# In TensorE's steps the waits for the bank and for constants are written ahead of the wait for the data

## The chip, the cores and the metric

One Trainium2 chip, all 8 of its cores, each running the same program on its own two sequences of a batch of 16. The metric is the device time of one execution in microseconds, that of the slowest core. In the views PE is TensorE's matmuls, PEld its weight loads, DVE VectorE, ACT ScalarE, POOL GpSimd and SP the engine that issues most DMAs; a name with a q behind it is that engine's sequencer. TensorE's clock is shown as the share that was granted.

## The reference

For x of shape (16, 256, 128), an attention block and a feed-forward block, each with a norm before it and another one around its result:

```
x = x + ln(attn(ln(x)));  x = x + ln(ffn(ln(x)))
pattention(x, K, V) = softmax(128**-0.5 * x @ K.T) @ V
attn(x): h = ln(x); q, k, v = pattention(h, K*, V*) for each of three pairs (128 rows each)
         o = causal attention of q, k, v in 16 heads of 8 channels
         x = pattention(o, pK, pV) + x
         x = pattention(ln(x), fK, fV) + x          # fK, fV have 512 rows
ffn(x):  relu(x @ quantize(W1).T + b1) @ quantize(W2).T + b2     # 512 hidden
```

## The kernel before

Each core has two sequences, A and B, of two tiles of 128 tokens (`t` is 0 or 1). Every engine runs a list of steps whose order is written out by hand (`in_order`). The two sequences are interleaved, so that one's matmuls run while the other's softmax or norm is on ScalarE, VectorE and GpSimd. All matmuls and transposes are TensorE's, and each writes into one of eight PSUM banks. A fixed list (`USES`) says which bank each step takes in turn. `await_bank` (L908 to L912) looks up who used the bank last and waits until the last reader of that use is done; where the bank was never used, or last by a fill, there is no wait. Fills are matmuls of ones that keep TensorE running in places with nothing else to do (L922).

Each step of TensorE is a function. It calls `pe.wait_ge` once for each thing that it needs, then issues its transposes or matmuls, and the last of these counts a semaphore up. A step can wait for three kinds of thing: the data, which another engine has just made (`s.act_tail[t].at("exp")` is ScalarE's exponential of tile t, for instance); a constant that is made or loaded once (the identity, weights, centred V, quantized W); and the bank. In the kernel before, most steps wait in the order constant, data, bank. `kq_T` (L944) has the bank ahead of the data:

```
def kq_T(s, t):
    await_bank(s, f"kq_T:{t}")
    pe.wait_ge(*s.dve_prob.at(f"k{t}"))
    nc.tensor.transpose(...)
```

Other steps named below: `kq` makes keys and queries of a tile (L954), `v_prob_T` and `v` the values, `row` and `col` the scores in two layouts (L1001, L1030), `max_T` transposes the row maxima (L1009), `pv` multiplies with the values (L1049). The tail of a tile is then `att_T`, `o_T`, `proj_logits` (L1069), `proj_prob_T`, `proj_out` (L1082), `mix_ln_T`, `mix_logits` (L1093), `mix_prob_T` twice, `mix_out` (L1109), `z_T`, `up` twice (L1126) and `down` (L1135, L1141). Every step whose name has a T in it for a transpose runs it through one helper, at L905, except `kq_T` and `max_T`. On the other engines ScalarE's copies out of PSUM are all at L533, its exponentials of the tail at L612 and L621, and VectorE's copy of the projection's probabilities is at L788.

Of the kernel before, what the change touches and what calls it, by code (L numbers as in the profile page):

```python
# [45 lines left out]
def build_block(nc, x, KT, V, pfKT, pfV, W, b, out):  # L46
# [23 lines left out]
    with ExitStack() as ctx:  # L70
# [177 lines left out]
        A, B = (sequence(n) for n in range(NS))  # L248
# [43 lines left out]
        def tile_bank(s, t, step):  # L292
            return bank_of(s, f"{step}:{t}")
# [603 lines left out]
        def _(pe):  # L897
# [24 lines left out]
                    mm(bank_of(A, name)[:, 0:P], ones[:], ones[:], start=True, stop=True)  # L922

            def weight_sums():
                pe.wait_ge(*act_sums.at("sum2"))
                await_bank(A, "sums")
                mm(bank_of(A, "sums")[:, 0:2], ones[:], W_sums[:], start=True, stop=True).then_inc(*pe_prep.done("sums"))

            def qkv_ln_T(s, t):
                pe.wait_ge(*pool_prep.at("ident"))  # L930
                pe.wait_ge(*s.dve_ln.at(f"ln{t}"))
                await_bank(s, f"h_T:{t}")
                transposes(tile_bank(s, t, "h_T"), [s.h_ln[:, t, :]]).then_inc(*s.pe_h.done(f"T{t}"))

            def qkv_logits(s, t):
                pe.wait_ge(K_loaded, 16)
                pe.wait_ge(*s.act_h.at(f"T{t}"))
                await_bank(s, f"qkv:{t}")
                mm(tile_bank(s, t, "qkv")[:, 0:3 * NP], s.hT[:, tile(t)], KT_sb[:], start=True, stop=True)\  # L939
                    .then_inc(*s.pe_qkv.done(f"logits{t}"))  # L940

# [6 lines left out]
                    .then_inc(*s.pe_kq_T.done(f"T{t}"))  # L948

            def kq(s, t):  # L950
                pe.wait_ge(V_loaded, 16)
                pe.wait_ge(*s.act_kq_T.at(f"T{t}"))
                await_bank(s, f"kq:{t}")
# [4 lines left out]
            def v_prob_T(s):  # L958
                for t in range(NT):
                    pe.wait_ge(*s.act_exp[t].at("v"))  # L960
                await_bank(s, "v_T")
                transposes(bank_of(s, "v_T"), [s.q_exp[:, t, 2, :] for t in range(NT)]).then_inc(*s.pe_v.done("prob_T"))

            def v(s):
                pe.wait_ge(V_loaded, 16)
                pe.wait_ge(*s.dve_v.at("prob_T"))
                await_bank(s, "v")
                for t in range(NT):
                    last = mm(bank_of(s, "v")[:, t * C:(t + 1) * C], s.vT_prob[:, tile(t)], V_sb[:, 2, :],
                              start=True, stop=True)  # L970
                last.then_inc(*s.pe_v.done("v"))
# [32 lines left out]
                            last.then_inc(*s.pe_row.done(f"row{u}_{g}"))  # L1004

            def max_T(s, t):
                pe.wait_ge(*s.dve_row.at(("max0_3", "max2_3")[t]))
                await_bank(s, f"max_T:{t}")
# [11 lines left out]
            def col(s, u):  # L1020

                keys, t = COL_QUADS[u]
                pe.wait_ge(s.max_moved[t], 16)
                if keys < t:
                    for g in range(G):
                        await_bank(s, f"col{u}", g)
                for j in range(G):
                    for g in range(G):
                        strip = s.strips[STRIP * g:STRIP * (g + 1), j]
                        last = mm(bank_of(s, f"col{u}", g)[:, j * P:(j + 1) * P], strip[:, 0, keys * P:(keys + 1) * P],  # L1030
                                  strip[:, 1, tile(t)], start=keys < t and j == 0, stop=j == G - 1, skip_group_check=True)
                        if j == G - 1:
                            last.then_inc(*s.pe_col.done(f"col{u}_{g}"))

            def pv(s, u):
                keys, t = COL_QUADS[u]
                pe.wait_ge(*s.act_col.at(f"exp{u}_3"))
                if u == keys:
                    pe.wait_ge(*s.act_v.at("one"))
                    pe.wait_ge(*s.dve_v.at("v1"))  # L1040
                if keys == 0:
                    await_bank(s, f"pv:{t}")
                v_rows = s.v_head[:].rearrange("p t h r -> p t (h r)")
                for j in range(G):
                    half, pair = divmod(j, 2)
# [6 lines left out]
                last.then_inc(*s.pe_pv.done(f"pv{u}"))  # L1052

            def att_T(s, t):
                pe.wait_ge(*s.act_pv.at(f"out{t}"))
                await_bank(s, f"att_T:{t}")
# [3 lines left out]
            def o_T(s, t):  # L1060
                pe.wait_ge(*s.dve_tail[t].at("o"))
                await_bank(s, f"o_T:{t}")
                transposes(tile_bank(s, t, "o_T"), [s.o_ln[:, t, :]]).then_inc(*s.pe_tail[t].done("o_T"))

            def proj_logits(s, t):
                pe.wait_ge(p_loaded, 16 * 8)
                pe.wait_ge(*s.act_tail[t].at("o_T"))
                await_bank(s, f"logits:{t}")
# [3 lines left out]
            def proj_prob_T(s, t):  # L1072
                pe.wait_ge(*s.act_tail[t].at("exp"))
                await_bank(s, f"prob_T:{t}")
                transposes(tile_bank(s, t, "prob_T"), [s.p_exp[:, t, :]]).then_inc(*s.pe_tail[t].done("prob_T"))

            def proj_out(s, t):
                pe.wait_ge(pf_loaded, 32)
                pe.wait_ge(*pool_V[0].at("centred"))
                pe.wait_ge(*s.dve_tail[t].at("prob_T"))  # L1080
                await_bank(s, f"out:{t}")
# [3 lines left out]
            def mix_ln_T(s, t):  # L1085
                pe.wait_ge(*s.dve_tail[t].at("y"))
                await_bank(s, f"ln_T:{t}")
                transposes(tile_bank(s, t, "ln_T"), [s.y1[:, t, :]]).then_inc(*s.pe_tail[t].done("ln_T"))

            def mix_logits(s, t):  # L1090
                pe.wait_ge(*s.act_tail[t].at("lnT"))
                await_bank(s, f"mix_logits:{t}")
# [3 lines left out]
            def mix_prob_T(s, t, h):  # L1096
                pe.wait_ge(*s.act_tail[t].at("mix_exp"))
                await_bank(s, f"mix_prob_T{h}:{t}")
# [4 lines left out]
            def mix_out(s, t):  # L1103
                pe.wait_ge(*pool_V[1].at("centred"))
                await_bank(s, f"mix_out:{t}")
# [5 lines left out]
                last.then_inc(*s.pe_tail[t].done("mix_out"))  # L1111

            def z_T(s, t):
                pe.wait_ge(*s.dve_tail[t].at("z"))
                await_bank(s, f"z_T:{t}")
                transposes(tile_bank(s, t, "z_T"), [s.z_ln[:, t, :]]).then_inc(*s.pe_tail[t].done("z_T"))

            def up(s, t, half):
                if half == 0:
                    pe.wait_ge(*pool_W.at("W1"))  # L1120
                    pe.wait_ge(*s.act_tail[t].at("zT"))
                step = ("up01", "up23")[half]
                await_bank(s, f"{step}:{t}")
# [4 lines left out]
                last.then_inc(*s.pe_tail[t].done(step))  # L1128

            def down(s, t):  # L1130
                u = tile_bank(s, t, "down")[:, 0:C]
                pe.wait_ge(b_loaded, 32)
                pe.wait_ge(*pool_W.at("W2"))
                await_bank(s, f"down:{t}")
# [77 lines left out]
```

## Time and profile before

| | |
|---|---|
| time, median of 3 runs | 72.79 us (72.61 to 76.65) |
| the profiled execution | 72.76 us |
| its span, first to last instruction of the slowest core | 70.7 us |
| spans of the eight cores | 70.3 to 70.7 us |
| busy: PE, DVE, ACT, POOL | 63.2, 49.1, 45.2, 32.2 us |

The profiled execution's time is that of the whole launch; its span leaves out some 2 us around the first and last instruction. All times in the rows are of the slowest core (core 1), counted from the start of its span.

### The profile page before, as it was taken

The numbers are of one execution on the slowest core, as the hardware profiler recorded it, in microseconds if no ns is written. First come the engines' busy times: TensorE is split into PE (matmuls) and PEld (weight loads), VectorE is DVE, ScalarE is ACT, GpSimd is POOL, SyncE is SP. The second block draws the span as 40 slices with busy tenths as digits, with TensorE's granted clock in tenths as the row PEclk, the third lists the DMA queues.
The fourth block names the chain that finished last, engine by engine and source line by source line (L and its number), as shares of the span: only waits on it lengthen the run. The fifth ranks groups of instructions, "written<-read, shape, count | busy, mean of one in ns | idle before, by whom it ended". The sixth has DMA issues, their size and how long they took to land.

```text
span 70.7 us, 2229 instructions; the slowest of 8 cores (70.3 to 70.7 us)
## 1 busy us (share of the span) xinstructions
PE 63.2 (89%) x814; PEld 51.0 (72%) x814; DVE 49.1 (69%) x163; ACT 45.2 (64%) x131; POOL 32.2 (45%) x57
## 2 busy tenths in 40 slices
PE   4999989999989879999999999998699899999800
PEld 4994558888966757787777877767466799999700
DVE  4892799789999979986822617158697666654750
ACT  3999696997610392166898899754745976556300
POOL 5507998907000699999300110300554736733330
PEclk9999999999999999999999999999999999999999
DMA  0979822268632220000000000000000000001111
GB/s 4 264 114 316 279 78 59 74 185 246 159 98 77 81 81 0 5 5 9 0 2 12 0 9 0 0 0 0 0 9 0 0 0 0 0 0 42 37 37 37
DMA packets 5514, 4.10 MB, mean 58 GB/s; under 512 B 608, under 2 KB 5024, under 8 KB 5504
## 3 DMA queue, kind: packets, MB, share of 16 engines
q1 hardware_dynamic: 5088, 3.71, 19.1%
q10 hardware_dynamic: 416, 0.26, 1.2%
q8 instruction: 6, 0.10, 0.5%
q14 instruction: 4, 0.03, 0.3%
HBM read 1.90 MB, written 0.26 MB: 31 GB/s over the span
## 4 chain that ended last, share of the span: by engine, by line
PE 72%; DVE 14%; issue 5%; ACT 3%; POOLq 1%; POOL 1%; DVEq 0%
PE bank L905 9%; PE bank L1049 9%; PE bank L922 7%; DVE a_nmax L761 6%; PE bank L917 5%; PE bank L1126 5%; PE bank L1093 5%; PE bank L1030 5%; PE bank L1109 5%; PE bank L980 4%; PE bank L1141 4%; PE bank L939 3%; PE bank L1001 3%; PE bank L1082 2%; ACT probs L598 2%
## 5 line engine op out<-in xcount | busy, mean ns | idle before, releaser
L761 DVE TENSOR_REDUCE a_nmax<-bank 128x2 f32<-128x512 f32 (+1 forms) x24 | 14.8, 680 | 1.4 <-PE bank L1001 1.4
L598 ACT ACTIVATE probs<-bank 128x512 f32<-128x512 f32 x24 | 12.5, 607 | 3.4 <-PE bank L1030 3.4
L922 PE MATMUL bank<-ones 128*128 128x128 f32 x64 | 10.5, 288 | 0.2 <-DVE a_nmax L761 0.2
L922 PEld LDWEIGHTS bank<-ones 128*128 128x128 f32 x64 | 8.8, 197 | 1.1 <-DVE a_nmax L761 0.4
L495 POOL TENSOR_TENSOR p_rstd<-p_var,power 128x1 f32<-128x1 f32 x4 | 2.2, 560 | 14.3 <-DVE p_var L800 14.3
L464 POOL TENSOR_SCALAR W_neg<-W_sb,W_nthr 128x512 f32<-128x512 f32 x2 | 4.0, 2000 | 6.1 <-DVE W_nthr L685 6.1
L638 ACT ACTIVATE hidden<-bank,b_sb 128x128 f32<-128x128 f32 x16 | 5.2, 370 | 2.5 <-PE bank L1126 2.5
L1049 PE MATMUL bank<-probs,v_head 128*32 128x128 f32 x192 | 6.5, 276 | 0.0
L574 ACT ACTIVATE q_exp<-bank,q_bias,q_rstd 128x128 f32<-128x128 f32 x12 | 5.4, 456 | 0.5 <-DVE q_bias L721 0.5
L1049 PEld LDWEIGHTS bank<-probs,v_head 128*32 128x32 f32 x192 | 4.9, 109 | 0.8 <-issue 0.2
L1126 PE MATMUL bank<-zT,W_q 128*128 128x128 f32 x32 | 5.0, 280 | 0.0
L1109 PE MATMUL bank<-pfV_sb,mT_exp 128*128 128x128 f32 x32 | 4.6, 283 | 0.2 <-ACT mT_exp L533 0.2
L917 PE MATMUL bank<-ones 128*128 128x128 f32 x16 | 3.8, 431 | 1.0 <-DVE ones L672 1.0
L980 PE MATMUL bank<-ident_bf,masks 32*128 32x128 bf16 (+1 forms) x160 | 3.8, 206 | 0.8 <-ACT probs L598 0.4
L1109 PEld LDWEIGHTS bank<-pfV_sb,mT_exp 128*128 128x128 f32 x32 | 4.0, 191 | 0.7 <-issue 0.4
L1126 PEld LDWEIGHTS bank<-zT,W_q 128*128 128x128 f32 x32 | 4.2, 191 | 0.3
L1141 PE MATMUL bank<-W_q,hidden 128*128 128x128 f32 x32 | 4.4, 279 | 0.0
L917 PEld LDWEIGHTS bank<-ones 128*128 128x128 f32 x16 | 3.5, 330 | 1.0 <-DVE ones L672 1.0
L980 PEld LDWEIGHTS bank<-ident_bf,masks 32*128 32x128 bf16 x160 | 2.3, 92 | 2.6 <-issue 2.2
L533 ACT ACTIVATE mT_exp<-bank 128x256 f32<-128x256 f32 x8 | 2.8, 383 | 2.0 <-PE bank L905 2.0
L533 ACT ACTIVATE nmaxT<-bank 16x128 fp32r<-16x128 f32 x4 | 1.1, 264 | 4.8 <-PE bank L1009 4.8
L1093 PE MATMUL bank<-pfKT_sb,fT 128*128 128x512 f32 x8 | 4.1, 594 | 0.0
(126 smaller groups left out, 155.6 us busy)
## 6 DMA issues: line engine op xcount, KB each, us to landing
strips<-kq_parts SPq DMA_DIRECT2D x11, 128.0 KB, 2.2
W_sb<-in_W SPq DMA_DIRECT2D x1, 512.0 KB, 7.0
pfV_sb<-in_pfV SPq DMA_DIRECT2D x1, 320.0 KB, 7.6
pfKT_sb<-in_pfKT SPq DMA_DIRECT2D x1, 256.0 KB, 5.9
out<-x_out SPq DMA_DIRECT2D x4, 64.0 KB, 1.7
KT_sb<-in_KT SPq DMA_DIRECT2D x1, 192.0 KB, 2.9
V_sb<-in_V SPq DMA_DIRECT2D x1, 192.0 KB, 4.9
masks<-masks SPq DMA_DIRECT2D x3, 64.0 KB, 2.0
```

Source lines behind the costliest of these rows:

```text
L574: nc.scalar.activation(s.q_exp[:, t, i, :], tile_bank(s, t, "qkv")[:, i * NP:(i + 1) * NP], ACT.Exp, bias=s.q_bias[:, t, i:i + 1], scale=s ...
L598: nc.scalar.activation(dst, bank_of(s, f"col{u}", g)[:].rearrange("p (a b) -> p a b", a=G), ACT.Exp)\
L761: nc.vector.tensor_reduce(s.a_nmax[:, t, g, js[0]:js[-1] + 1], bank_of(s, f"row{u}", g)[:].rearrange("p (a b) -> p a b", a=len(js)), axis= ...
L905: last = nc.tensor.transpose(bank_[:, i * P:(i + 1) * P], src, ident[:])
L917: mm(BANKS[7][:, 0:P], ones[:], ones[:], start=True, stop=True)
L922: mm(bank_of(A, name)[:, 0:P], ones[:], ones[:], start=True, stop=True)
L980: mm(heads[g][:, :, STRIP * i:STRIP * (i + 1)], masks[at, which, i, :], unit, start=i == 0, stop=False, skip_group_check=True)
L1049: last = mm(tile_bank(s, t, "pv")[32 * g:32 * g + 32, half * P:(half + 1) * P], v_rows[:, keys, at:at + 32], probs, start=(j, keys) == (0, ...
L1093: mm(tile_bank(s, t, "mix_logits")[:], s.fT[:, tile(t)], pfKT_sb[:, NP:NP + NF], start=True, stop=True)\
L1109: last = mm(tile_bank(s, t, "mix_out")[:, 0:C], s.mT_exp[:, t, a, :], pfV_sb[:, 1 + a, :], start=a == 0, stop=a == KC - 1)
L1126: last = mm(tile_bank(s, t, step)[:, i * P:(i + 1) * P], W_q[:, 0, a * P:(a + 1) * P], s.zT[:, tile(t)], start=True, stop=True)
L1141: last = mm(u, s.hidden[:, a, tile(t)], W_q[:, 1, a * C:(a + 1) * C], start=False, stop=a == FC - 1)
```

## The change

In 21 of TensorE's steps the calls to wait are reordered: the bank first, then constants, then the data. No wait is added or taken away, no matmul moves, and the other engines' programs are untouched. Where a step's constants already stood ahead of its data, only the bank moves. In the layer norm's transposes, `qkv_logits` and `v`, the first uses of banks have no wait for one, so that little or nothing is moved there.

```
             def kq(s, t):
+                await_bank(s, f"kq:{t}")
                 pe.wait_ge(V_loaded, 16)
                 pe.wait_ge(*s.act_kq_T.at(f"T{t}"))
-                await_bank(s, f"kq:{t}")
...
             def col(s, u):
                 keys, t = COL_QUADS[u]
-                pe.wait_ge(s.max_moved[t], 16)
                 if keys < t:
                     for g in range(G):
                         await_bank(s, f"col{u}", g)
+                pe.wait_ge(s.max_moved[t], 16)
...
             def pv(s, u):
                 keys, t = COL_QUADS[u]
-                pe.wait_ge(*s.act_col.at(f"exp{u}_3"))
                 if u == keys:
                     pe.wait_ge(*s.act_v.at("one"))
                     pe.wait_ge(*s.dve_v.at("v1"))
                 if keys == 0:
                     await_bank(s, f"pv:{t}")
+                pe.wait_ge(*s.act_col.at(f"exp{u}_3"))
...
             def att_T(s, t):
+                await_bank(s, f"att_T:{t}")
                 pe.wait_ge(*s.act_pv.at(f"out{t}"))
-                await_bank(s, f"att_T:{t}")
...
             def proj_out(s, t):
+                await_bank(s, f"out:{t}")
                 pe.wait_ge(pf_loaded, 32)
                 pe.wait_ge(*pool_V[0].at("centred"))
                 pe.wait_ge(*s.dve_tail[t].at("prob_T"))
-                await_bank(s, f"out:{t}")
...
             def up(s, t, half):
+                step = ("up01", "up23")[half]
+                await_bank(s, f"{step}:{t}")
                 if half == 0:
                     pe.wait_ge(*pool_W.at("W1"))
                     pe.wait_ge(*s.act_tail[t].at("zT"))
-                step = ("up01", "up23")[half]
-                await_bank(s, f"{step}:{t}")
```

`weight_sums`, `max_T`, `o_T`, `proj_prob_T`, `mix_ln_T`, `mix_logits`, `mix_prob_T` and `z_T` are edited as `att_T` is; `qkv_ln_T`, `qkv_logits`, `v` and `proj_logits` as `kq` is; in `v_prob_T` the bank's wait moves ahead of two waits for data. `mix_out` and `down` wait for the bank ahead of their constants instead of behind; their data waits, the last of all in both kernels, are not touched.

## Rows read from the trace of the kernel before

**Rows 1.** The page: busy time and share of TensorE; the chain that ended last, by engine.

```profile
PE 63.2 (89%) x814; PEld 51.0 (72%) x814; DVE 49.1 (69%) x163; ACT 45.2 (64%) x131; POOL 32.2 (45%) x57
...
PE 72%; DVE 14%; issue 5%; ACT 3%; POOLq 1%; POOL 1%; DVEq 0%
```

**Rows 2.** Stretches: length, busy us of PE, PEld, DVE, ACT, POOL, clock, DMA share, GB/s.

```profile
17.00:24.00 7.00, 6.38 (x126) 5.26 (x126) 6.91 (x17) 2.30 (x8) 0.87 (x2) 1.00 0.42 111
...
56.00:65.30 9.30, 9.30 (x81) 8.95 (x81) 5.29 (x25) 6.20 (x21) 4.88 (x10) 1.00 0.02 7
```

**Rows 3.** Idle time before weight loads, by releaser: us in total, times, longest.

```profile
PEld bank L1082 <- issue: 1.2, 2, 0.7
...
PEld bank L905 <- ACT p_exp L612: 0.7, 2, 0.5
```

**Rows 4.** The sequencer's instructions at three lines: duration in ns, first and last start.

```profile
L912 PEldq EVENT_SEMAPHORE  x86: 51/51/1087, 12.0 to 64.3; - x86
...
L944 PEldq EVENT_SEMAPHORE  x3: 51/51/51, 10.4 to 16.2; - x3
...
L1080 PEldq EVENT_SEMAPHORE  x4: 51/51/51, 38.7 to 50.6; - x4
```

**Rows 5.** Timeline near 49.9 us: start, duration, engine, line, what [idle before].

```profile
49.66 0.19 ACT L612 ACTIVATION_READ_ACCUMULATOR p_exp<-bank,p_nmax 128x1 f32 x1
...
49.90 0.14 PEld L905 LDWEIGHTS bank<-ident,p_exp 128*128 128x128 f32 x1 [0.24 <-ACT p_exp L612]
49.91 0.33 PE L905 MATMUL bank<-ident,p_exp 128*128 128x128 f32 x1
```

**Rows 6.** Timeline near 55.3 us.

```profile
54.88 0.38 ACT L533 ACTIVATE mT_exp<-bank 128x256 f32<-128x256 f32 x1 [0.56 <-PE bank L905]
...
55.41 0.35 PE L1109 MATMUL bank<-pfV_sb,mT_exp 128*128 128x128 f32 x1 [0.24 <-ACT mT_exp L533]
```

**Rows 7.** Timeline near 13 and 15.7 us.

```profile
12.69 0.38 ACT L533 ACTIVATE kqT_prob<-bank 128x256 f32<-128x256 f32 x1
...
13.17 0.35 PE L954 MATMUL bank<-kqT_prob,V_sb 128*128 128x128 f32 x1
...
15.73 0.35 PE L954 MATMUL bank<-kqT_prob,V_sb 128*128 128x128 f32 x1
```

**Rows 8.** Timeline near 48.2 and 50 to 50.8 us.

```profile
48.22 0.35 PE L1082 MATMUL bank<-pfV_sb,pT_exp 128*128 128x128 f32 x1 [0.26 <-DVE pT_exp L788]
...
49.97 0.35 DVE L824 SCALAR_TENSOR_TENSOR y<-bank,m_rsum,y 128x128 f32<-128x128 f32 x1
...
50.27 0.29 DVE L788 COPY pT_exp<-bank 128x128 f32<-128x128 f32 x1
...
50.82 0.35 PE L1082 MATMUL bank<-pfV_sb,pT_exp 128*128 128x128 f32 x1 [0.58 <-DVE pT_exp L788]
```

**Rows 9.** Timeline, and one row of the chain that ended last (start, us, what).

```profile
28.26 0.44 PE L905 MATMUL bank<-ident,oT_raw 128*128 128x128 f32 x2
...
28.64 0.28 PE L922 MATMUL bank<-ones 128*128 128x128 f32 x1
...
28.86 0.28 PE L1009 MATMUL bank<-ident,a_nmax 128*16 128x128 f32 x1
...
29.13 0.45 PE bank L922 x4
...
33.18 0.33 PE L1030 MATMUL bank<-strips 32*128 32x128 f32 x4
...
43.00 0.33 PE L1082 MATMUL bank<-pfV_sb,pT_exp 128*128 128x128 f32 x1
...
46.22 0.44 PE L905 MATMUL bank<-ident,oT_raw 128*128 128x128 f32 x2
```

**Rows 10.** Timeline near 61 us.

```profile
60.73 0.28 ACT L533 ACTIVATE zT<-bank 128x128 f32<-128x128 f32 x1 [0.54 <-PE bank L905]
...
61.08 0.19 PEld L1126 LDWEIGHTS bank<-zT,W_q 128*128 128x128 f32 x1
```

More of the change, by code:

```diff
@@ L950, in kq @@
             def kq(s, t):
+                await_bank(s, f"kq:{t}")
                 pe.wait_ge(V_loaded, 16)
                 pe.wait_ge(*s.act_kq_T.at(f"T{t}"))
-                await_bank(s, f"kq:{t}")
                 mm(tile_bank(s, t, "kq")[:, 0:P], V_sb[:, 1, :], s.kqT_prob[:, t, 0, :], start=True, stop=True)
@@ L1006, in max_T @@
             def max_T(s, t):
+                await_bank(s, f"max_T:{t}")
                 pe.wait_ge(*s.dve_row.at(("max0_3", "max2_3")[t]))
-                await_bank(s, f"max_T:{t}")
                 nc.tensor.transpose(tile_bank(s, t, "max_T")[0:G * G, 0:P],
@@ L1026, in col @@
                         await_bank(s, f"col{u}", g)
+                pe.wait_ge(s.max_moved[t], 16)
                 for j in range(G):
@@ L1042, in pv @@
                     await_bank(s, f"pv:{t}")
+                pe.wait_ge(*s.act_col.at(f"exp{u}_3"))
                 v_rows = s.v_head[:].rearrange("p t h r -> p t (h r)")
@@ L1054, in att_T @@
             def att_T(s, t):
+                await_bank(s, f"att_T:{t}")
                 pe.wait_ge(*s.act_pv.at(f"out{t}"))
-                await_bank(s, f"att_T:{t}")
                 transposes(tile_bank(s, t, "att_T"), [s.oT_raw[:, half, tile(t)] for half in range(2)])\
@@ L1060, in o_T @@
             def o_T(s, t):
+                await_bank(s, f"o_T:{t}")
                 pe.wait_ge(*s.dve_tail[t].at("o"))
-                await_bank(s, f"o_T:{t}")
                 transposes(tile_bank(s, t, "o_T"), [s.o_ln[:, t, :]]).then_inc(*s.pe_tail[t].done("o_T"))
             def proj_logits(s, t):
+                await_bank(s, f"logits:{t}")
                 pe.wait_ge(p_loaded, 16 * 8)
                 pe.wait_ge(*s.act_tail[t].at("o_T"))
-                await_bank(s, f"logits:{t}")
                 mm(tile_bank(s, t, "logits")[:, 0:NP], s.oT[:, tile(t)], pfKT_sb[:, 0:NP], start=True, stop=True)\
@@ L1072, in proj_prob_T @@
             def proj_prob_T(s, t):
+                await_bank(s, f"prob_T:{t}")
                 pe.wait_ge(*s.act_tail[t].at("exp"))
-                await_bank(s, f"prob_T:{t}")
                 transposes(tile_bank(s, t, "prob_T"), [s.p_exp[:, t, :]]).then_inc(*s.pe_tail[t].done("prob_T"))
             def proj_out(s, t):
+                await_bank(s, f"out:{t}")
                 pe.wait_ge(pf_loaded, 32)
@@ L1080, in proj_out @@
                 pe.wait_ge(*s.dve_tail[t].at("prob_T"))
-                await_bank(s, f"out:{t}")
                 mm(tile_bank(s, t, "out")[:, 0:C], s.pT_exp[:, tile(t)], pfV_sb[:, 0, :], start=True, stop=True)\
@@ L1085, in mix_ln_T @@
             def mix_ln_T(s, t):
+                await_bank(s, f"ln_T:{t}")
                 pe.wait_ge(*s.dve_tail[t].at("y"))
-                await_bank(s, f"ln_T:{t}")
                 transposes(tile_bank(s, t, "ln_T"), [s.y1[:, t, :]]).then_inc(*s.pe_tail[t].done("ln_T"))
             def mix_logits(s, t):
+                await_bank(s, f"mix_logits:{t}")
                 pe.wait_ge(*s.act_tail[t].at("lnT"))
-                await_bank(s, f"mix_logits:{t}")
                 mm(tile_bank(s, t, "mix_logits")[:], s.fT[:, tile(t)], pfKT_sb[:, NP:NP + NF], start=True, stop=True)\
@@ L1096, in mix_prob_T @@
             def mix_prob_T(s, t, h):
+                await_bank(s, f"mix_prob_T{h}:{t}")
                 pe.wait_ge(*s.act_tail[t].at("mix_exp"))
-                await_bank(s, f"mix_prob_T{h}:{t}")
                 transposes(tile_bank(s, t, f"mix_prob_T{h}"),
@@ L1103, in mix_out @@
             def mix_out(s, t):
+                await_bank(s, f"mix_out:{t}")
                 pe.wait_ge(*pool_V[1].at("centred"))
-                await_bank(s, f"mix_out:{t}")
                 for a in range(KC):
@@ L1113, in z_T @@
             def z_T(s, t):
+                await_bank(s, f"z_T:{t}")
                 pe.wait_ge(*s.dve_tail[t].at("z"))
-                await_bank(s, f"z_T:{t}")
                 transposes(tile_bank(s, t, "z_T"), [s.z_ln[:, t, :]]).then_inc(*s.pe_tail[t].done("z_T"))
             def up(s, t, half):
+                step = ("up01", "up23")[half]
+                await_bank(s, f"{step}:{t}")
                 if half == 0:
@@ L1121, in up @@
                     pe.wait_ge(*s.act_tail[t].at("zT"))
-                step = ("up01", "up23")[half]
-                await_bank(s, f"{step}:{t}")
                 for i in range(2):
@@ L1130, in down @@
             def down(s, t):
+                await_bank(s, f"down:{t}")
                 u = tile_bank(s, t, "down")[:, 0:C]
@@ L1133, in down @@
                 pe.wait_ge(*pool_W.at("W2"))
-                await_bank(s, f"down:{t}")
                 mm(u, ones[:], b2_sb[:], start=True, stop=False)
```

12 lines of the change are left out of this document (5 added, 7 removed).

## The prediction, made before the changed kernel ran

> **What bounds the kernel now.** I read four views. The page's first part says that TensorE is nearly full, 63.2 us or 89% of the span, and the row of the chain that ended last gives it 72% of that chain, VectorE 14% [rows 1]. The table by stretches shows where it is not full [rows 2]: 6.38 of 7.00 us from 17 to 24 us, where VectorE has 6.91, against 9.30 of 9.30 in the last stretch before its end, both at a granted clock of 1.00. So time that TensorE loses is mostly time of the kernel, except where the thing that it next waits for comes from an engine that was late anyway. The third view, idle time before weight loads, names the two kinds of late start that matter here [rows 3]. Some loads end their idle time on a named releaser (p_exp twice, 0.7 us). Others, those of `proj_out` (L1082) above all, show "issue": the load itself waited for nothing, since the wait stood ahead of it, in the sequencer.
>
> **Where a wait really stands.** The fourth view lists the sequencer's EVENT_SEMAPHORE instructions by line [rows 4]. In a step with several waits one rides on the first weight load, the rest stand ahead in instructions of their own, up to two in each. Which one rides decides everything. Line 944 is the second written wait of `kq_T`, line 1080 the third of `proj_out`; they have rows (x3, as the fourth `kq_T` has no bank to wait for; x4). Line 912, the bank's wait, has 86. Lines 1055, 1061, 1073, 1086, 1091, 1097 and 1114, the data waits that are written first in their steps, have none, and the idle time of those steps' loads ends on a named releaser [rows 3]. `kq_T` is the telling one: it is the step that already has the bank first and the data second, as the change wants it everywhere, and it is the data's wait (L944) that became an instruction of its own. So the first written wait rides on the load and the later ones stand ahead of it. In the kernel before, (data, bank) steps have the best order there is: the bank is checked early, and the data's wait rides. The change turns this round: the bank's wait rides, and the data's wait becomes an EVENT_SEMAPHORE after which the load is still to be issued.
>
> **The prices**, all as the time from the end of the operation waited for to the first matmul:
> - data rides on the load: ScalarE's p_exp ends at 49.66 + 0.19 = 49.85, load 49.90, matmul 49.91, so 0.06 (the load 0.05) [rows 5];
> - data in one instruction ahead: mT_exp ends at 54.88 + 0.38 = 55.26, matmul 55.41, so 0.15 [rows 6];
> - data in one instruction ahead, but as the second of two waits in it: kqT_prob ends at 13.07, matmul 13.17, so 0.10 [rows 7]. In this form the instruction's own row runs on while it waits (up to 1087 ns against 51, the L912 row), and less is left to do after it [rows 4];
> - data in the first of two instructions ahead, as in `proj_out`: pT_exp's copy ends at 50.27 + 0.29 = 50.56, matmul 50.82, so 0.26 [rows 8].
> The number of instructions doesn't change anywhere; only places do. Two waits give one instruction, three give one with two waits, four give two.
>
> **The edits, by kind.** (a) Data leaves the load: `weight_sums`, `max_T`, `att_T`, `o_T`, `proj_prob_T`, `mix_ln_T`, `mix_logits`, `mix_prob_T`, `z_T` and `pv` with a bank to wait for, some 40 steps. Price where the data comes last with TensorE idle: 0.15 - 0.06 = +0.09. (b) Constant, data, bank becomes bank, constant, data (`kq`, `v`, `proj_logits`, the first `up`): one instruction still, but data is now its first wait: 0.15 - 0.10 = +0.05. (c) `proj_out` (L1082): data moves from the first of two instructions to the second: 0.15 - 0.26 = -0.11. (d) `col`: a bank that comes last, before the matmul at 33.18 [rows 9], moves to the load: -0.05, the same difference as in (b). (e) `mix_out`, `down`, the layer norm's transposes and the constants' steps: same place for the wait that is late, or waits long met; nothing. `kq_T`, the masks, `row` and the fills aren't touched.
>
> **What is hidden.** Matmuls in a row come 0.11 apart (four in 0.45 [rows 9]), and a load runs under the matmul before its own. If a step's load still starts before its matmul's turn, its wait costs nothing wherever it stands. What hides most of (a) is thus the queue of matmuls in front; were it empty the price is 0.09 each. From the timeline I looked for steps of kinds (a) to (d) in which the load starts within 0.25 us of the data and the matmul is later than the one before allows. In order of time:
> - `kq` of sequence A, tile 0 (13.17): +0.05, but the next step, `v_prob_T`, starts only when ScalarE's exponential is in; absorbed. `kq` A, tile 1 (15.73 [rows 7]): +0.05, carried on through the transposes behind it into VectorE's stretch, which is full [rows 2].
> - `att_T` B, tile 0 (28.26): +0.09, but then `max_T` A, tile 1, waits for VectorE (28.86, while the matmul before it started at 28.64, twice 0.11 ago), and pays its own +0.09. These two rows are in series and the second wait absorbs the first: +0.09 in all [rows 9].
> - `col` A, 1 (33.18): -0.05.
> - `o_T` A, tile 1: the load runs under a long matmul, which hides its delay, but `proj_out`, right behind (43.00), has its two instructions after it in the sequencer: +0.04, half of (a) [rows 9].
> - `att_T` B, tile 1 (46.22), like the one above: +0.09 [rows 9].
> - `proj_out` A, tile 1 (48.22): -0.11 [rows 8].
> - `proj_prob_T` B, tile 1 (49.91): +0.09, of which VectorE takes back 0.05, since its copy (50.27) starts only when `y` is done (49.97 + 0.35), not when the transpose is [rows 5, 8].
> - `proj_out` B, tile 1 (50.82): -0.11 [rows 8].
> - `up` A, tile 1, with zT last (it ends at 61.01, the load starts 0.07 later at 61.08, as in the third price and not 0.05 as in the first), and `up` B, tile 1, 2.3 us on in the same way: +0.05 each [rows 10].
> Sum: 0.05 + 0.09 - 0.05 + 0.04 + 0.09 - 0.11 + (0.09 - 0.05) - 0.11 + 0.05 + 0.05 = +0.14 us. Nothing on SP's, GpSimd's, ScalarE's or VectorE's own queues is moved; they only get their data so much later. What is queued behind a data wait in its new place is the rest of TensorE's program; before, it was queued behind the same wait on the load, so no new blocking arises, only the longer issue.
>
> **A rule of the Trainium skill.** The rows show 0.15 against 0.06, one instruction ahead against none. "Perfetto Trace Analysis", section "Per-instruction lifecycle", says that a tensor instruction is decoded before it waits, and sits in a wait queue, while after a sequencer's own instruction the next one is fetched and decoded only when that one has run. By this rule the diff, which reads as a saving, puts decoding behind the data. The rows agree in sign. "TensorE: Matmul & The Clock Gate", in the steps of an issued matmul, gives about 62 ns for such a decode of a MATMUL in the sequencer; as an estimate from that page (a) would cost 0.06 and not 0.09, and the sum would be about 0.1; it leaves the forecast where it is.
>
> **Bounds of the sum.** Upwards: nothing is absorbed (+0.05, +0.09, +0.05), and five more steps of kind (a), whose loads follow their data by under 0.07 but whose matmuls stand behind another (two near 47.3, one each at 54.4, 56.7, 57.6), pay up to 0.09 each, 0.45: in all +0.8 with the 0.14. I take 0.14, as these five matmuls follow the one before by the usual 0.11 or 0.43. Downwards: only (c) and (d) count, as where a wait that rides isn't quicker on these steps: -0.27.
>
> **The rivals.**
> 1. It gains, as the words of the change suggest: the last written wait rides. Then `kq` would go from 0.10 to 0.06 twice, `proj_out` from 0.26 to 0.06 twice, `mix_out` from 0.15 to 0.06 three times, `up` from 0.10 to 0.06 twice, `col` once 0.05: 0.08 + 0.40 + 0.27 + 0.08 + 0.05 = 0.9, so 71.9. For it speaks only the diff's idea; the L944 row and the missing rows of the first written data waits speak against it [rows 4].
> 2. It ends slower, by one mechanism: the sequencer is held at a data wait, and with its later issue the queue of matmuls in front runs dry, so that the roughly 40 steps of (a) begin to show their 0.09. Five exposed beyond my list give 73.4; 17 (1.5/0.09) are the point from which it is over 2%, all 40 give 76.4. Against it: the last stretch is full with five such steps in it [rows 2], and the idle time of loads that ended on a releaser or on issue comes to few cases [rows 3].
> 3. The order makes no difference: waits are sorted or checked at once whatever the order. 72.8. The difference between [rows 5] and [rows 6] speaks against it, but in the time alone it can't be told from the forecast.
>
> **How the numbers follow.** The profiled execution took 72.76 us, 70.7 of it the span, the rest lying around it and untouched; the median of the runs is 72.79, 0.03 above. 72.76 + 0.14 = 72.90, or 72.93 by the median: 72.9. Chances: forecast (72.7 to 73.1) 0.70; rival 3 0.12; rival 1 0.06; rival 2 0.12, of which 0.02 beyond 74.2. The range takes in the bounds: 72.79 - 0.27 gives 72.5, and 72.79 + 0.8 = 73.6; the upper end needs every cover to fail at once, so I stop at 73.4, where five more are exposed; rival 1 and the far part of rival 2 stay out, under 2 in 10. A measurement of this kernel tells about 2%, 1.46 us, from no change: faster by that 0.01, within it 0.97, slower 0.02.
>
> **What the profile after would show.** EVENT_SEMAPHORE rows at the lines of the data waits and far fewer at the bank's line; the loads of p_exp, o_ln and oT_raw transposes with "issue" in place of a named releaser; these matmuls 0.15 after their data, those of `proj_out` 0.15 instead of 0.26, `up` 0.15 instead of 0.10; the number of TensorE's instructions the same. Wrong would be: first matmuls 0.06 after their data in more steps than before (rival 1), or gaps of TensorE in the stretch from 56 us on, which has none now (rival 2).

## The result, and the profile of the changed kernel

The changed kernel takes 73.27 us (median; 73.12 to 73.82, 9 runs) against 72.79 beside it (72.61 to 78.78, 9 runs): a ratio of 1.0091, 95% interval 1.0058 to 1.0124. I had said 72.9, +0.14 us; it is +0.48 by the medians and +0.66 by the ratio. The sign held, and 73.27 lies inside the range of 72.5 to 73.4, but above the 72.7 to 73.1 to which I had given 0.70; the size was off by more than three times. (Executions in which one or more cores ran markedly slower than the rest are left out of every ratio below: up to half of a kernel's runs, and five of six in one.)

The waits went where the prediction put them. In the changed kernel the sequencer's instructions at the bank's line have shrunk from 86 to 24, the data waits have got rows of their own, and `kq_T`'s and `proj_out`'s constants stand as they did [rows 4]. One row of the view by line for each of L912, L944, L1056 (`att_T`'s data), L1081 (`proj_out`'s data) and L1080, core 4, the slowest:

```profile
L912 PEldq EVENT_SEMAPHORE  x24: 51/51/51, 14.2 to 40.5; - x24
...
L944 PEldq EVENT_SEMAPHORE  x3: 51/51/51, 10.5 to 16.3; - x3
...
L1056 PEldq EVENT_SEMAPHORE  x4: 51/51/51, 28.4 to 46.8; - x4
...
L1081 PEldq EVENT_SEMAPHORE  x4: 51/51/51, 39.2 to 51.2; - x4
...
L1080 PEldq EVENT_SEMAPHORE  x4: 51/51/51, 39.1 to 50.6; - x4
```

TensorE has the same work, busy time and share as before (first the page's row, answering [rows 1]), and the two stretches are as full as they were (then the view by stretches, answering [rows 2], over the same microseconds):

```profile
PE 63.2 (89%) x814; PEld 50.4 (71%) x814; DVE 49.4 (69%) x163; ACT 45.3 (64%) x131; POOL 32.1 (45%) x57
```

```profile
17.00:24.00 7.00, 6.39 (x122) 5.27 (x126) 6.92 (x16) 2.41 (x8) 0.88 (x2) 1.00 0.43 116
56.00:65.30 9.30, 9.28 (x78) 8.90 (x79) 5.71 (x28) 6.45 (x23) 5.17 (x10) 1.00 0.02 7
```

What did change is what idle time before loads ends on (the view of waits, answering [rows 3]; the kernel before first, for the row that [rows 3] leave out). The transposes behind L905 show "issue" nine times instead of six and for 2.3 us instead of 1.4, p_exp has no row of its own any more, and `proj_out` has its issue rows still.

```profile
PEld bank L905 <- issue: 1.4, 6, 0.3
```

```profile
PEld bank L905 <- issue: 2.3, 9, 0.5
...
PEld bank L1082 <- issue: 1.2, 3, 0.6
```

The prices can be read off the timeline of the changed kernel, in the places of [rows 5, 8]. The start, the duration, then the engine:

```profile
50.23 0.19 ACT L612 ACTIVATION_READ_ACCUMULATOR p_exp<-bank,p_nmax 128x1 f32 x1
...
50.53 0.14 PEld L905 LDWEIGHTS bank<-ident,p_exp 128*128 128x128 f32 x1 [0.30 <-issue]
50.57 0.30 PE L905 MATMUL bank<-ident,p_exp 128*128 128x128 f32 x1
50.90 0.29 DVE L788 COPY pT_exp<-bank 128x128 f32<-128x128 f32 x1
51.31 0.30 PEld L1082 LDWEIGHTS bank<-pfV_sb,pT_exp 128*128 128x128 f32 x2 [0.64 <-issue]
51.34 0.46 PE L1082 MATMUL bank<-pfV_sb,pT_exp 128*128 128x128 f32 x2 [0.47 <-DVE pT_exp L788]
```

p_exp ends at 50.42 and its transpose starts at 50.57: 0.15 in place of 0.06. pT_exp ends at 51.19 and `proj_out` starts at 51.34: 0.15 in place of 0.26. Both are the forecast's numbers, and the medians over the eight cores differ by 0.01 at most: 0.14 for 0.05 at this p_exp, 0.15 and 0.14 for 0.25 at the two `proj_out` of tile 1.

The surprise is 8 us earlier, at `proj_out` of sequence A, tile 0 ([rows 9] have it at 43.00, right behind `o_T`). Timeline of before, core 1:

```profile
42.89 0.27 PE L905 MATMUL bank<-ident,o_ln 128*128 128x128 f32 x1
42.95 0.30 PEld L1082 LDWEIGHTS bank<-pfV_sb,pT_exp 128*128 128x128 f32 x2
```

and of the changed kernel, core 4, with the rows of the two sequencer's instructions of that step (from the view by line, cut to this window):

```profile
43.23 0.27 PE L905 MATMUL bank<-ident,o_ln 128*128 128x128 f32 x1
43.60 0.46 PE L1082 MATMUL bank<-pfV_sb,pT_exp 128*128 128x128 f32 x2
```

```profile
L1080 PEldq EVENT_SEMAPHORE  x1: 51/51/51, 43.4 to 43.4; - x1
...
L1081 PEldq EVENT_SEMAPHORE  x1: 51/51/51, 43.5 to 43.5; - x1
```

From 0.11 us between the two matmuls (42.89 to 43.00) it has become 0.37 (43.23 to 43.60), on seven of the eight cores. I had given this place +0.04.

To see where the rest went I took, for each step, its first matmul's start in the eight cores' traces, the median, and the difference from before. Up to 11 us this wanders by up to 0.25 us from one kernel to another (at 10.6 us it is +0.17 in a kernel below whose steps there are those of before, and +0.25 in one whose steps there are those of the changed kernel, which itself has 0.00). So only differences within one trace, from one step to the next, tell anything. It wanders once more between 29.5 and 36 us: the changed kernel's shift goes by -0.11 and then by +0.12 there, by -0.05 and +0.01 in a second trace of the same kernel. From 11 us:

| place | forecast | measured |
|---|---|---|
| `kq` A, 1 | +0.05 | +0.04 |
| `att_T` B, 0 and `max_T` A, 1 | +0.09 | +0.02 (+0.09, -0.03, +0.03, then -0.07 at the masks at 29.5 us) |
| `col` A, 1 | -0.05 | -0.04 |
| `o_T` A, 1 as I named it, `proj_out` A, 0 | +0.04 | +0.26 |
| `att_T` B, 1 | +0.09 | +0.06 |
| `proj_out` A, 1 | -0.11 | -0.11 |
| `proj_prob_T` B, 1 | +0.04 | +0.04 (+0.09, then -0.05) |
| `proj_out` B, 1 | -0.11 | -0.11 |
| `mix_prob_T` A, 1 | 0 | +0.03 |
| `up` A, 0 | 0 | +0.04 |
| `up` A, 1 and B, 1 | +0.10 | +0.09 |
| other places, and what the wandering leaves | 0 | +0.04 |
| last `up` | +0.14 | +0.36 |

The median core's span, over all runs, went from 70.6 to 71.1 us, 0.1 more than the traced +0.36; the traced execution of before was itself 0.1 us under the median of its kind (70.5 against 70.6). The ratio's interval means +0.42 to +0.90 us, so that it lies above what the trace places; where the rest of it arises is open.

### The profile page after: what moved, and what is told of

It reads as the page before. It is cut to its first block, busy times and chain, and to the rows that moved or that the text cites. A ratio compares the mean times of both kernels' runs of the same rounds, so it can differ in the third digit from the quotient of the medians.

```text
span 71.3 us, 2229 instructions; the slowest of 8 cores (70.5 to 71.3 us)
## 1 busy us (share of the span) xinstructions
PE 63.2 (89%) x814; PEld 50.4 (71%) x814; DVE 49.4 (69%) x163; ACT 45.3 (64%) x131; POOL 32.1 (45%) x57
## 4 chain that ended last, share of the span: by engine, by line
PE 64%; DVE 14%; ACT 11%; issue 5%; POOLq 1%; POOL 1%; ACTq 1%; DVEq 0%
PE bank L1049 9%; PE bank L905 8%; PE bank L922 6%; DVE a_nmax L761 6%; PE bank L1126 5%; PE bank L1093 5%; PE bank L1030 5%; PE bank L1109 5%; PE bank L980 4%; PE bank L1141 4%; ACT v_head L533 3%; ACT strips L533 3%; PE bank L1001 3%; PE bank L1082 2%; ACT L533 2%
```

## The experiments

The runs fall into three groups, each with the kernel before beside it (medians of the runs that enter the ratios: 72.8, 72.8 and 72.7 us); the first four kernels are of the first group, those with two instructions at the place, `o_T` with two, and the last one of the third. Spans below are of the slowest core unless said otherwise.

**The changed kernel again, and with the stream shifted.** The stop at `proj_out` A, 0 stood next to something I had not looked at: counted in TensorE's instructions in the trace (a wait of the sequencer's is one, a load and its matmul two), `o_T`'s matmul is the 1277th and the 1280th falls in that step (5 x 256, by the theory in the expectations below that the stream comes in stretches of 256, with an edge after each), and packets of 16 KiB of instructions arrive as TensorE goes on. So I ran the same kernel again, and shifted the stream by waits on a semaphore met long before, put into the warm-up:

```
             def warm():
                 ...
+                for _ in range(2 * k + 1):              # k = 2 or 4 more instructions
+                    pe.wait_ge(*dve_prep.at("ones"))
```

> The changed kernel once more, beside the others of this call. All theories: 1.005 to 1.010 of the kernel before; proj_out of A, tile 0 late as in the first trace of it (its first matmul 0.37 us after that of the o_T transpose ahead, against 0.11 before).

Measured: 73.83 us (73.04 to 75.06, 6 runs), 1.011 [1.0034, 1.0185], from the three runs up to 73.33; 0.37 us from `o_T` to `proj_out` on all eight cores. The stop is the kernel's, not the execution's.

> The changed kernel with four EVENT_SEMAPHORE instructions more in TensorE's list, on a semaphore that was met long before, while the first matmuls of ones are queued; nothing else changes but the place in the instruction stream of all that follows. Theory R (refill): the extra 0.2 us ahead of proj_out of A, tile 0 is the sequencer's pause where one stretch of 256 instructions ends and the next begins; counted in the program, that step's first instruction is the 1276th. Four further on, the pause falls ahead of o_T's wait, where the sequencer waits anyway: the matmul of proj_out follows o_T's by 0.15 and not 0.37, the kernel gains 0.2 us, ratio near 1.004. Rival S (the step): two instructions of their own behind a late o_T cost 0.2 us whatever the place: 0.37 as before, ratio near 1.007 to 1.009.

Measured: 73.07 us (12 runs), 1.001 [0.9981, 1.0038]; 0.21 us on seven cores, 0.35 on one. I had expected 0.15 us and a ratio of 1.004.

> As the kernel with four instructions more, but two. Theory R: the pause now falls between o_T's wait and its weight load or just behind it, so still behind the wait for the data; the 0.2 us stay, between the wait and the transpose or between transpose and proj_out; ratio as the changed kernel's, 1.007 to 1.009. Rival S: the same ratio, but all of the time between the transpose and proj_out, 0.37.

Measured: 73.01 us (12 runs), 1.0011 [0.9986, 1.0035]; 0.21 us on seven cores, 0.35 on one. Two instructions were enough, where I had expected four to be needed: my reckoning of where the edge has to fall was off.

> The kernel before with the same four instructions more. Theory R: its data wait rides on o_T's load, so the sequencer has its pause while that load waits, here as there: no difference, ratio 1.000 within 0.002. Rival T (every extra instruction on TensorE's queue costs by itself): 0.1 us each, 0.4 us, ratio 1.005.

Measured: 72.89 us (12 runs), 1.0004 [0.9981, 1.0028], and 0.11 us as in before. Four more instructions cost nothing by themselves, and the kernel before had no stop to lose.

So the +0.26 is two things: 0.10 that stays (0.11 to 0.21), and 0.16 that depends on where the instructions lie. The traces' ends agree with that: less each trace's shift at 11.5 us, the last `up` is at +0.36 in the changed kernel and at +0.15 and +0.16 with two and four instructions more. The times agree less well. A ratio of 1.001 is under 0.1 us over before, where the traces leave 0.15; what else the shift in the warm-up gave back isn't placed.

**Two more instructions ahead of the place, or behind it.** The warm-up also sets how the kernel starts, so the shift was repeated at the place itself: in `mix_logits` of B, 0, two steps ahead of `proj_out` A, 0, or in `pv` of B, 1, right behind it.

```
             def mix_logits(s, t):                   # or: def pv(s, u): if s is B and u == 1:
+                if s is B and t == 0:
+                    for _ in range(4):              # two more instructions
+                        pe.wait_ge(*dve_prep.at("ones"))
                 await_bank(s, f"mix_logits:{t}")
```

> The changed kernel with two more instructions in the TensorE sequencer (waits on a semaphore met long before), put two steps ahead of proj_out of A tile 0, in mix_logits of B tile 0; nothing else differs, the start of the kernel least of all. Theory (the 0.16 us stop at proj_out of A tile 0 belongs to the place of that step's instructions in the stream, whose 1280th falls in it, and to the instruction packet that is asked for only after the held o_T): moved two places on, the stop is gone on most cores, o_T to proj_out reads 0.21 us in place of 0.37 us, the packet lands before 43.1 us, and the median span falls by about 0.16 us. Rival (what helped with two and four instructions in the warm-up was the warm-up itself, another start of the loads): still 0.37 us here. Rival (chance, differing from execution to execution): a mix of both over the cores.

Measured: 73.11 us (72.93 to 74.11, 10 runs), 1.0065 [1.0031, 1.0099]; 0.21 us on all eight cores. At the place the forecast came true, in the whole time it can't be told: the interval overlaps the changed kernel's (1.0058 to 1.0124), and the median core's span over the runs is 71.0 us against 71.1, not the 0.16 less that I had expected. Timeline and the sequencer's rows, core 5:

```profile
43.29 0.28 PE L905 MATMUL bank<-ident,o_ln 128*128 128x128 f32 x1
43.46 0.30 PEld L1082 LDWEIGHTS bank<-pfV_sb,pT_exp 128*128 128x128 f32 x2
...
43.49 0.46 PE L1082 MATMUL bank<-pfV_sb,pT_exp 128*128 128x128 f32 x2
```

```profile
L1080 PEldq EVENT_SEMAPHORE  x1: 51/51/51, 43.3 to 43.3; - x1
...
L1081 PEldq EVENT_SEMAPHORE  x1: 51/51/51, 43.4 to 43.4; - x1
```

> The same two instructions, put into the step behind proj_out of A tile 0 (pv of B, strips 1). Theory of the place in the stream: up to proj_out nothing is moved, so 0.37 us from o_T to proj_out on at least 6 of 8 cores, and the time of the changed kernel, 73.2 to 73.4 us. Rival (the number of instructions in the whole stream matters, or where its last block ends): 0.21 us as with two instructions in the warm-up.

Measured: 73.3 us (4 runs), 1.0107 [1.0042, 1.0172]; 0.37 us on five cores, 0.21 on three. I had asked for six of eight; what sets the three others apart follows, why they are so is open.

In all kernels with the change's `o_T`, each core either stops or doesn't, and the instruction packet nearest to the place tells which. On the 29 cores with 0.35 or 0.37 us (7, 8, 7, 5, 1 and 1 of eight in the changed kernel, its repeat, the kernel of kind (a) alone below, and the ones with two behind, two and four in the warm-up) it starts 0.78 to 1.44 us after `o_T`'s matmul. On the 27 with 0.21 us it starts between 1.40 before and 0.33 after it. There is no core in between. The sequencer's rows say where the time goes: `proj_out`'s first instruction (L1080 in the changed kernel) starts 0.14 or 0.15 us after `o_T`'s matmul on each of the 29 cores, and 0.01 us before it on each of the 27; from there on both kinds run alike. The packet's row and its place, by the view of DMA from 43.3 to 45.3 us in 40 slices, the changed kernel's core 4, where it lies at 44.1:

```profile
DMA  0000000000000000900000000000000000000000
...
q8 instruction: 1, 0.02, 3.2%
```

and from 43.0 to 43.8 us in the kernel with two instructions ahead, core 5, where it lies at 43.1:

```profile
DMA  0000090000000000000000000000000000000000
...
q8 instruction: 1, 0.02, 7.1%
```

On a stopping core the packet comes after the stop, so it isn't what the stop waits for. What is shown is that the stop goes with the place in the stream: two instructions ahead of it took it away on 15 of 16 cores, two behind it on three of eight. In all kernels whose `o_T` has its data wait on the load it is 0.11 us on every core (56 cores), whether the packet is early or up to 0.88 us late, and L1080's instruction starts 0.12 us before the matmul. My reading is argued, not shown: both stop and packet follow from an edge in the stream being passed only behind the held wait, with TensorE's queue empty, while in the kernel before it is passed as the load waits. "Runtime: NRT & Kernel Launch" of the Trainium skill, section "Instruction fetch mechanics", says that instructions are refilled in blocks of 16 KiB, 256 of them, over a queue that the sequencer drives, and that crossing a block costs one step of that queue's tail and is mostly hidden. The packets of 16 KiB agree with the block in size. In place they agree roughly: the stop falls between the 1277th and the 1278th instruction and not at the 1280th, and the packets come 207 to 293 of TensorE's instructions apart (before, core 0). If it is the block's edge, then it is hidden in the kernel before and costs 0.16 us where a wait stands just ahead of it. What the sequencer does in these 0.16 us no run shows.

**`o_T` as before.**

```
             def o_T(s, t):
-                await_bank(s, f"o_T:{t}")
                 pe.wait_ge(*s.dve_tail[t].at("o"))
+                await_bank(s, f"o_T:{t}")
```

> The changed kernel with o_T alone as before (data, then bank). Where the data's wait of o_T stands ahead of its load, proj_out of A, tile 0 was 0.26 us later in the trace: 0.10 for the instructions that are issued one after the other behind the late data, 0.16 for a pause of the sequencer. If that site is the whole excess over the forecast, this version's time is 0.4 to 0.6 us under the changed kernel's (ratio 1.000 to 1.003), and in the trace proj_out follows the transpose by 0.11. If the excess lies elsewhere, in many steps, the trace still gains 0.26 there, but the time stays near 1.006 to 1.009.

Measured: 0.11 us at the place on all eight cores, so both parts of the +0.26 are gone, and spans of 70.8 to 71.1 us against the changed kernel's 70.5 to 71.3. But the time is 73.94 us (73.75 to 73.99, 6 runs), 1.016 [1.0136, 1.0183]. Execution time less the slowest core's span is 2.74 to 2.89 us in its six runs; in before it is 1.75 to 2.0 in nearly all. The extra 1.0 us lies outside the spans. (Inside, the median core's span over the runs is 70.9 us, against 71.1 changed and 70.6 before: 0.2 of the 0.26 came back. In its one trace the last `up` is still at +0.30 over the shift at 11.5 us, 0.11 of it from the stretch between 29.5 and 36 us that wanders.) The view of DMA from 71.5 to 74.5 us, core 3 with its span of 71.1 us, shows one thing there:

```profile
DMA  0000000000000000000800000000000000000000
...
q8 instruction: 1, 0.02, 2.2%
```

an instruction packet at 73.0, after all the work, on every core; in the kernels above the last one comes at 64 to 66 us, or at 50 to 52 us with none after it, but for one core of the kernel with two behind (72.4).

> The changed kernel with o_T as it was before (data written first) and two met waits in the warm-up. o_T as before alone gave 0.11 us from o_T to proj_out and spans of 71.1 us on the slowest core, 0.4 us under the changed kernel, but 2.8 us between the slowest core's span and the execution's time where every other kernel has 1.8 to 1.9 us, with one instruction packet landing at 72.8 us, after the last work. Theory: that 1.0 us is a matter of where the stream's last block is asked for and moves with the instructions' places: here 1.8 to 1.9 us beside the span, no packet at 72 us, and 72.9 us in all (72.7 to 73.1). Rival: the order of o_T's waits costs it itself: 73.9 us again.

Measured: 73.04 us (72.54 to 74.45, 10 runs), 1.0031 [1.0003, 1.006]; median core's span 70.7 us. The 0.9 us are back with two instructions more, so the order of `o_T`'s waits did not cost them. But the late packet is not gone, as I had expected: it starts at 71.4 to 71.8 us on seven cores, 1 us earlier than with `o_T` back alone, and the time beside the span scatters from 1.8 to 2.4 us. The outside microsecond goes with how the stream is placed, since nothing else in the program differs; that it is this packet is not shown. Single runs have it in other kernels too (2.4 to 2.8 us in three of the ten with two instructions ahead).

**One kind alone.** Before, with kind (a) of the prediction reordered (`weight_sums`, `max_T`, `pv`, `att_T`, `o_T`, `proj_prob_T`, `mix_ln_T`, `mix_logits`, `mix_prob_T`, `z_T`), or with all the others (`kq`, `v`, `col`, `proj_logits`, `proj_out`, `mix_out`, `up`, `down` and the early ones).

> The kernel before with kind (a) of the change alone: the bank ahead of the data in the steps with two waits, and in pv. By the prices: att_T and max_T 0.02 together, proj_out behind o_T 0.26, att_T of B 0.09, proj_prob_T of B 0.09 less 0.05, no gain at proj_out and no loss at kq and up: +0.4 in the trace, ratio 1.006 to 1.012, as slow as the whole change or slower. Rival: the loss comes from the constants' steps; then 1.000.

Measured: 75.0 us over six runs, only one of which could enter a ratio, so none is given; that one has 73.02 us. By the medians of the cores in its trace the last `up` is +0.51 us, or 0.39 over its shift at 11.5 us, with +0.26 at `proj_out` A, 0 and none of the -0.11 of `proj_out` A, 1.

> The kernel before with the rest of the change alone: steps with constants, proj_out, col, mix_out, down. By the prices: kq +0.05, col -0.05, proj_out of tile 1 twice -0.11, up three times +0.04: about -0.09, ratio 0.997 to 1.000. Rival: the order of waits in these steps costs too, 1.003 or more.

Measured: 72.78 us (12 runs), 1.000 [0.9979, 1.002]; `proj_out` A, 1 -0.11, B, 1 -0.13, the `up` steps +0.04 each. Kinds (b) to (e) cancel, and what is left of the loss is kind (a)'s, as its one trace has it.

**The opposite order.** If the first written wait rides, the wait that is met last should be written first, `proj_out`'s and `mix_out`'s too, which neither kernel does. First in every step, `kq_T` and the waits for the later of two tiles in `v_prob_T` and `row` included:

```
             def proj_out(s, t):
+                pe.wait_ge(*s.dve_tail[t].at("prob_T"))
                 pe.wait_ge(pf_loaded, 32)
                 pe.wait_ge(*pool_V[0].at("centred"))
-                pe.wait_ge(*s.dve_tail[t].at("prob_T"))
                 await_bank(s, f"out:{t}")
...
             def mix_out(s, t):
+                pe.wait_ge(*s.act_tail[t].at("mix_prob_T0"))
                 pe.wait_ge(*pool_V[1].at("centred"))
...
```

> A version that puts the wait which comes last first in every step of TensorE (ident, K, V, p, pf, W1, centred V and the bank behind it; kq_T too), so that it rides on the load. col is as in the change. By the prices against the kernel before: up to -0.09 at each of qkv_logits, kq_T and the first kq, -0.05 at two more kq, -0.05 at col, -0.20 and -0.15 at proj_out of tile 1, -0.09 at two or three mix_out, -0.05 at three up: -0.7 to -0.9 us in the trace where nothing is absorbed, ratio 0.988 to 0.992. Rival: other engines' chains take it back: 0.998 or more.

Measured: 75.04 us (73.58 to 76.29, 6 runs), 1.020 [1.0152, 1.0247] from the three runs up to 74.34: the worst ratio of all, where 0.988 to 0.992 was expected. Its steps did gain where they should: by the medians of the cores it was 0.21 us ahead at 17.7 us, and between 20 and 64 us it gained 0.3 more. Between them it lost 1.1 us at one place, on every core. `row` (L1001) stands there and waits for strips that SyncE moves. First the timelines of that issue and of `row`, then the issue's row in the view of DMA (the number at its end is the time from issue to landing), of before, core 1,

```profile
15.80 0.59 SPq L379 DMA_DIRECT2D strips<-kq_parts  x1
...
19.12 0.65 PE L1001 MATMUL bank<-strips 32*128 32x128 f32 x16
...
strips<-kq_parts SPq DMA_DIRECT2D x1, 128.0 KB, 2.6
```

and of this one, core 0:

```profile
15.43 0.59 SPq L379 DMA_DIRECT2D strips<-kq_parts  x1
...
19.95 0.67 PE L1001 MATMUL bank<-strips 32*128 32x128 f32 x16 [1.09 <-DMA strips<-kq_parts]
...
strips<-kq_parts SPq DMA_DIRECT2D x1, 128.0 KB, 4.5
```

The transfer was issued 0.37 us sooner, but landed 4.5 us after its issue instead of 2.6, at 19.9 instead of 18.4 us, and `row` started right behind it, 0.83 us later than before. All eight cores have this, with 4.1 to 4.5 us; in the kernels above it is 2.5 to 2.8, but for 4.9 on one core of kind (a) alone. This kernel's instruction packet also arrives at 15.8 to 16.3 us, 2 us sooner than in any other (17.6 to 18.5), into the busiest stretch of DMA and while the transfer is on its way. Whether that is what delayed the transfer isn't shown, and it isn't needed for it: on the core with 4.9 us the packet came at 17.7 us. SyncE's next issue is long as well, 1.2 to 1.7 us on seven cores, but 0.59 as before on core 3, which has the same gap: it isn't the cause. After the gap the granted clock from 19 to 30 us is 0.84 on this core and on core 3, where the six others and before have 1.00:

```profile
19.00:30.00 11.00, 9.25 (x176) 7.37 (x177) 8.57 (x18) 2.98 (x7) 5.57 (x4) 0.84 0.25 72
```

So the time was lost to one late transfer and not to what a wait costs. That being early brought it on is argued, not shown. I then tried the same order where no transfer is near: `proj_out`, `proj_logits`, `col`, `mix_out` and `up` alone, the rest as before.

> The kernel before with the wait that is met last written first in proj_out, proj_logits, col, mix_out and up alone; the other steps, all of the first 17 us among them, as before. Theory (only the wait written first rides on the load and costs 0.06 us; each instruction more ahead of the load costs 0.05 us after the late wait): proj_out of A1 and B1 0.20 us each sooner, mix_out of B1 0.09 us, col A1 and the up steps 0.05 us each, less what is absorbed: TensorE's last matmul 0.4 us (0.3 to 0.6) sooner, 72.4 us (72.2 to 72.7), a ratio of 0.994. With the same order in every step the trace already shows these shifts behind 20 us, beside a stall of 1.1 us at 18 us which this kernel should not have. Rival (the gain goes into another wait, or a block edge falls on a held step): no shift of the end, 72.8 us.

Measured: 72.33 us (72.2 to 72.45, 6 runs) against 72.72, a ratio of 0.9932 [0.9906, 0.9957], as forecast, and the fastest version here. It has no gap at `row`, and its packet comes at 17.7 to 18.5 us. The timeline at the place of [rows 8], core 5:

```profile
50.39 0.29 DVE L788 COPY pT_exp<-bank 128x128 f32<-128x128 f32 x1
50.73 0.30 PEld L1082 LDWEIGHTS bank<-pfV_sb,pT_exp 128*128 128x128 f32 x2 [0.57 <-DVE pT_exp L788]
50.73 0.49 PE L1082 MATMUL bank<-pfV_sb,pT_exp 128*128 128x128 f32 x2 [0.38 <-DVE pT_exp L788]
```

pT_exp ends at 50.68, `proj_out` starts 0.05 later: 0.26 with two instructions ahead, 0.15 with one after the data, 0.05 with none, and the load's idle time now ends on the named copy. By the medians of the cores: `col` A, 1 -0.05, `proj_out` A, 1 -0.20 and B, 1 -0.22, `mix_out` -0.09 and -0.05, `up` -0.05 twice (A, 1 and B, 1) and +0.04 once (A, 0), and some +0.03 behind each, where the next step takes it back; from 25 us to the last `up` -0.46.

## Why the prediction was right or wrong

- **Where each wait stands** was right: the first written rides, the others stand ahead. The rows by line show it, and the fastest version was built on it. One of the signs was read too strongly: in the kernel before, the transposes at L905 end their idle time on "issue" six times (1.4 us, more than `proj_out`'s 1.2), so that "issue" alone doesn't tell where a wait stands.
- **The prices** were right: 0.15 for 0.06 at p_exp, 0.15 for 0.26 at `proj_out`. `up` had +0.05 forecast and +0.04 to +0.05 measured; `col` -0.05 and -0.04.
- **The step that failed** is the term "`o_T` A, tile 1 ... `proj_out`, right behind (43.00) ... +0.04, half of (a)". It measured +0.26, more than half of the loss by the medians. (The tile was misnamed too: in the order of steps, this `proj_out` is A, tile 0, behind `o_T` A, tile 1.) Two parts make it up. The load of `o_T` runs late, and then `proj_out`'s two instructions and its load come one after the other behind it: with the edge out of the way 0.21 us from matmul to matmul instead of 0.11, +0.10, where I had halved a price instead of counting what is issued behind the wait. And the sequencer, now held at a wait near the stream's 1280th instruction, starts `proj_out`'s first instruction 0.16 us late, with nothing queued: +0.16. I had not looked at instruction packets at all, and "no new blocking arises, only the longer issue" is the sentence that hid it.
- **`att_T` B, 0 and `max_T` A, 1**: +0.09 forecast, +0.02 measured. The second wait did absorb the first as I said, and the masks behind, which wait for VectorE in its full stretch, absorbed most of the rest.
- **Missed places**: `up` A, 0 (+0.04) and `mix_prob_T` A, 1 (+0.03).
- **Sum**: 0.14, plus 0.22 at `proj_out` A, 0, less 0.07 at the masks and 0.03 at `att_T` B, 1, plus 0.07 for the missed places, gives 0.33; the trace has 0.36, the spans 0.4 to 0.5, the runs +0.48 by the medians and +0.66 by the ratio. The step that failed is thus 0.22 of a miss of 0.34 to 0.52. That 0.33 and 0.36 lie so close is in part luck, given the wandering above.
- **The side sum** with 0.06 in place of 0.09 for kind (a) was added up wrongly: it is 0.05, not about 0.1. Measured, (a) cost 0.09 (0.144 less 0.053 at p_exp, medians of the cores).
- **Rival 1** (the last written rides) is out: nothing is at 0.06 that wasn't. **Rival 3** (no difference) is out: 1.0091 with an interval clear of 1, and 0.15 against 0.05 in two kernels. **Rival 2** (the sequencer held at a wait runs the queue dry) came true at one place, where TensorE did run dry behind a held wait, but not as the general decay that I priced; the stretch from 56 us on is still full.

## What to carry to other kernels

Write the wait that is met last first in its step, so that it rides on the load (shown as a gain in five of the late steps, 0.9932; in every step the same order met a late transfer and ended at 1.020); each instruction of the sequencer's that is left to run after the late wait costs 0.05 to 0.1 us at every place where the engine has run dry. When waits move into the sequencer, look past the step: count what it still has to issue behind the held wait, and see whether a packet of the instruction stream arrives near there. Changes of a few tenths of a microsecond need a control that only shifts the stream (here two instructions that do nothing brought the changed kernel's ratio from 1.0091 to 1.0011 in the warm-up, 1.0065 at the place and 1.0107 behind it), or placement will be read as mechanism.

## What the runs showed of the hardware that was not expected

- Held at a wait a few instructions ahead of the stream's 1280th, the sequencer starts the third instruction behind the wait 0.16 us late on 29 of 56 cores; the sign is an instruction packet that starts 0.78 us or more behind the released matmul. Behind a wait that rides on a load it loses nothing (56 cores of seven kernels, packets up to 0.88 us behind).
- The placement of the stream can cost 1.0 us outside every core's span: 2.8 us between span and execution time in six runs of six, 1.8 to 2.4 with two instructions more.
- In the kernel whose steps came 0.2 to 0.4 us sooner, one transfer of 128 KB, issued at 15.3 to 15.7 us, landed after 4.1 to 4.5 us in place of 2.5 to 2.8, on all eight cores. Why is open.
